# Both parts of the feed-forward weight operands alternate element by element in SBUF

## The chip, the cores and the metric

The kernel runs on one core of one Trainium2 chip. The metric is the device time of one execution in microseconds. Shown are three runs of the kernel before, and one profiled execution of it.

## What is computed

One layer of a conditioned transformer, 64 sequences of 128 tokens, width 512, 16 heads, feed-forward width 2048, all in float32:

```python
scale, shift = split(silu(sin_emb(timestep)) @ W_ada + b_ada)
x = ln(src) * (1 + scale) + shift
q, k, v = (x @ Wq + bq), (x @ Wk + bk), (x @ Wv + bv)
scores = where(mask, -inf, (q / sqrt(32)) @ k.T + attention_bias)
x = x + (softmax(scores) @ v) @ Wo + bo
h = ln(x) * g2 + beta2
out = x + gelu2(h @ W1 + b1) @ W2 + b2          # gelu2(x) = x * sigmoid(1.702 x)
```

## The kernel before

The program has three parts that follow each other: a setup, attention (two sequences at a time), and the feed-forward part, `feed_part`. The change touches the last one and the class `Weights` that prepares its weights.

**Products in two parts.** TensorE multiplies float32 numbers in one pass when they are rounded to its own format (`F32R`). To keep precision every operand is held as two such numbers, a high part h (the rounded value) and a low part l (what is left). A product is then three matmuls, `three` (lines 1598 to 1601): h with h, h with l, l with h. For each of them the loaded operand (128 columns, the "stationary" one) is loaded anew, also where two matmuls in a row use the same one. So each matmul has one weight load, and the load runs while the matmul ahead of it still streams its moving operand.

**Fewer products.** The feed-forward matrices are multiplied block by block with Strassen's scheme in Winograd's form: of a 2 x 2 split of each operand seven combinations are formed ("factors": three raw blocks and four sums), and seven products take the place of eight. `FACTOR` says which factor of one operand meets which of the other.

**Two halves.** The 64 sequences are worked on in 16 groups of four. The first half, `up`, goes through all groups and multiplies by W1; its result goes to DRAM (`gated`). The second half, `down`, goes through all groups again and multiplies by W2. In either half a group has 8 units (j), each with 7 products of 2 pieces of 3 matmuls, 42 matmuls with 256 moving columns. In `up` the loaded operand is a factor of W1, a slice of 128 of the 256 columns in `wc`, and the moving one is a factor of the activations, `T` (T0 and T1 by turns). In `down` the loaded operand is a factor of the activations, in `gs` (gs0 and gs1 by turns of units), and the moving one is a factor of W2, in `wc`. `up` has in its units 0 and 2 also transposes of the next group (line 246).

**Who writes what.** The tile `wc` is [128, 8 units, 2 parts, 7 factors, 256 columns]: each of its 8 places holds W1's unit m first, and W2's unit m later (units m of 0 to 7 are W1's, of 8 to 15 W2's; `AT` gives the place). `gs` is [128, 2 parts, 7 factors, 256]. ACT writes the high parts ("high", line 325 for `wc`, line 1432 for `gs`), three raw factors in one instruction (768 columns) and four sums in another (1024); DVE writes the low parts ("low", lines 330 and 1556): it subtracts the high part, which it reads, from the number itself. Before the change the 256 high parts of a factor lie next to each other, and the low parts 7 x 256 elements further on. `T` is written likewise (line 274).

**Order.** Each engine runs a program of its own, written out in order, with semaphores between them. For `down`: the high of unit k + 2 waits until TensorE has finished unit k, whose buffer it takes; the low waits for the high; TensorE's unit k + 2 waits for its lows (`s_ready`), the first three of its products for the raw ones alone. In each group's last unit DVE and ACT also drain the seven sums from PSUM (lines 1572 and 1438).

**Places in SBUF.** The tensors are allotted one after the other. `T0`, `T1`, `gs0`, `gs1` and attention's wq, wk, wv and wo start at multiples of 128 bytes of a partition; `wc` starts 32 bytes past one, `gu` and `s1p`, which follow it, too. Attention's xT, and cT start 64 bytes past one. Every slice that TensorE loads or moves starts a multiple of 512 bytes after the start of its tensor (`cT`, and `xT` as loaded operand, included).

Of the kernel before, what the change touches and what calls it, by code (L numbers as in the profile page):

```python
# [20 lines left out]
F32 = mybir.dt.float32  # L21
F32R = mybir.dt.float32r
I32 = mybir.dt.int32
U8 = mybir.dt.uint8
ACT = mybir.ActivationFunctionType
ALU = mybir.AluOpType

P = 128
# [151 lines left out]
class SecondNorm:  # L180
# [79 lines left out]
    def sums(self, pool, n, e, parts=range(4)):  # L260
        at_least(pool, self.xt_copied, n * 4 + (e * 2 + 2))
        combine(pool, slot(slots(self.turned(n, e))), B_TYPE, self.t_part, n * 2 + e, self.t_sums, parts)
# [12 lines left out]
                          self.T[u][:, 0, ops, e, :].bitcast(F32), ALU.subtract).then_inc(self.t_ready, 1)  # L275


class Weights:

    AT = (3, 4, 5, 6, 7, 1, 0, 2)  # L280
# [32 lines left out]
    def of(self, m, piece):  # L313
        raw = self.raw[self.place(m)]
        return raw[1] if piece else raw[0][:, 1:4, :]

    def sums(self, pool, m):
        at_least(pool, self.raw_in[self.place(m)], self.arrived(m))
        combine(pool, slot(self.raw[self.place(m)]), A_TYPE if m < self.units else B_TYPE, self.w_part, m, self.w_sums)

    def high(self, act, m, piece):
        at_least(act, self.raw_in[self.place(m)], self.arrived(m))
        if piece:
            at_least(act, self.w_sums, m + 1)
        act.activation(self.wc[:, self.AT[m % self.units], 0, (RAW, COMBINED)[piece], :], self.of(m, piece), ACT.Copy).then_inc(self.w_hi, 1)

    def low(self, dve, m, piece):
        at_least(dve, self.w_hi, 2 * m + piece + 1)
        ops, at = (RAW, COMBINED)[piece], self.AT[m % self.units]
        dve.tensor_tensor(self.wc[:, at, 1, ops, :], self.of(m, piece), self.wc[:, at, 0, ops, :].bitcast(F32),  # L330
                          ALU.subtract).then_inc(self.w_ready, 1)


# [756 lines left out]
def feed_part(nc, block, hold, d, norm, weights, places, resid, gated, psX, out):  # L1090
# [6 lines left out]
    with ExitStack() as ctx:  # L1097
# [266 lines left out]
        def _(act):  # L1364
# [60 lines left out]
            def high(k, s, piece):  # L1425
                t, ops = columns(k, s), (RAW, COMBINED)[piece]
                if piece:
                    at_least(act, s_sums, k + 1)
                else:
                    at_least(act, g_in[s], ((k - s) // 4 + 1) * 2 * DMA)  # L1430
                    at_least(act, acc_done, (k - 1) * 7)
                act.activation(gs[s % 2][:, 0, ops, :], t[:, ops.start + 1:ops.stop + 1, :], ACT.Copy).then_inc(s_hi, 1)  # L1432

            def drain(n):
                for m, i in enumerate(COPY_ORDER):
# [20 lines left out]
        def _(dve):  # L1456
# [96 lines left out]
            def low(k, s, piece):  # L1553
                t, ops = columns(k, s), (RAW, COMBINED)[piece]
                at_least(dve, s_hi, 2 * k + (piece + 1))
                dve.tensor_tensor(gs[s % 2][:, 1, ops, :], t[:, ops.start + 1:ops.stop + 1, :],  # L1556
                                  gs[s % 2][:, 0, ops, :].bitcast(F32), ALU.subtract).then_inc(s_ready, 1)

            def drain(n, u, m):

# [34 lines left out]
        @block.tensor  # L1595
        def _(pe):
            def three(out_ap, stat, moving, start, stop):
                (sh, sl), (mh, ml) = stat, moving
                pe.matmul(out_ap, sh, mh, start=start, stop=False)  # L1599
                pe.matmul(out_ap, sh, ml, start=False, stop=False)  # L1600
                return pe.matmul(out_ap, sl, mh, start=False, stop=stop)  # L1601

            def product(i, j, u):
                a, b = FACTOR[i]
                for e in range(2):
                    last = three(psU[i][:, 0:H], [wc[:, weights.AT[j], h, a, e * P:(e + 1) * P] for h in range(2)],
                                 [T[u][:, h, b, e, :] for h in range(2)], e == 0, e == 1)
                last.then_inc(up_done, 1)

            def up(n, j, u, first):  # L1610
                k = n * J + j
                freed = {1: (p5_copied, k), 6: (u2_ready, k), 7: (u3_ready, k), 5: (p1_copied, k + 1),
                         2: (c11_ready, k), 4: (c21_ready, k), 3: (c12_ready, k)}
                for i in UP_ORDER:
                    if i in (1, 6):
                        if first:
                            pe.wait_ge(weights.w_ready, 2 * j + (1 if i == 1 else 2))
                        if j == 0:
                            at_least(pe, norm.t_ready, n * 4 + (3 if i == 1 else 4))
                    at_least(pe, *freed[i])  # L1620
                    if first and j == 0 and i == 3:
                        pe.wait_ge(norm.rows_ready, B)
                    if i == 2 and has(n, 1) and j in turns_at(first):
                        for half in range(2):
                            norm.transpose(pe, n + 1, turns_at(first).index(j), half)
                    product(i, j, u)

            def before_down():
                pass

            def down(n, j, u, first):
                k = n * J + j
                if first:
                    pe.wait_ge(weights.w_ready, 2 * J + 2 * j + 2)
                    if j == 0:
                        freed = {4: (u2_ready, K), 6: (u3_ready, K), 7: (p5_copied, K), 5: (c11_ready, K), 3: (c21_ready, K)}
                for i in ACC_ORDER:
                    if i == 1:
                        at_least(pe, s_ready, 2 * k + 1)
                    if i == 6:  # L1640
                        at_least(pe, s_ready, 2 * k + 2)
                    if j == 0:
                        if not first:
                            if i in DRAIN_ORDER:
                                at_least(pe, drained, (n - 1) * 5 + (DRAIN_ORDER.index(i) + 1))
                            else:
                                at_least(pe, copied, (n - 1) * 2 + (COPY_ORDER.index(i) + 1))
                        elif i in freed:
                            pe.wait_ge(*freed[i])
                    a, b = FACTOR[i]  # L1650
                    for half in range(2):
                        last = three(acc[i][:, half * H:(half + 1) * H], [gs[j % 2][:, h, a, half * P:(half + 1) * P] for h in range(2)],
                                     [wc[:, weights.AT[j], h, b, :] for h in range(2)], j == 0 and half == 0, j == J - 1 and half == 1)
                    last.then_inc(acc_done, 1)

            run(pe, up, down, before_down)


def layer(nc, d, out):
# [7 lines left out]
    with ExitStack() as hold, nc.Block() as block, ExitStack() as whole:  # L1667
# [29 lines left out]
        rd = at_once(*((f"rd{i}", [P, 4, DM], F32) for i in range(2)))  # L1697
        shared("zone", [P, 12288])
        second = SecondNorm(nc, whole, hold, resid, ident, turn, 4, d["W1"].shape[1], r0, r, hTf, [T0, T1])
        wc, gu, s1p = at_once(("wc", [P, 8, 2, 7, 2 * P], F32R), ("gu", [P, 4, 4, 2 * P], F32), ("s1p", [P, 2, 2 * P], F32))  # L1700
        halves = gu[:, :, :, :].rearrange("p (s t) q n -> p s (t q) n", s=2)
        places = (gu, s1p, (p1c, p5c), rd, [gs0, gs1], [gbuf0, halves[:, 1, :, :], halves[:, 0, :, :], gbuf1], gbuf_x,
                  [t[:, :, :] for t in (c1, e2, e4, u2d, u3d, e5)], b2_bc)
# [42 lines left out]
```

## Time and profile before

| | |
|---|---|
| timed runs, us | 2445.57, 2448.05, 2451.18; median 2448.05 |
| span of the profiled execution, us | 2446.8 |
| mean granted TensorE clock | 0.990 |
| setup and attention, us from the start | 0 to about 1080 |
| first half of the feed-forward part | about 1080 to 1745 |
| second half of the feed-forward part | about 1780 to the end |

The span is that of the one execution that the profiler recorded, from its first to its last instruction; the profile gives no other time for it. PE is TensorE's matmuls, PEld its weight loads, DVE VectorE, ACT ScalarE, POOL GpSimd, SP the engine that issues the DMAs. A matmul's recorded duration is its passage through the array, and the next one starts long before it ends; how fast a stream of matmuls runs is read from their starts. "PEclk" is the granted clock of TensorE, 1.00 being the level of 2.4 GHz and 0.50 that of 1.2 GHz.

### The profile page before, as it was taken

Reading aid. Unit: us, or ns where it says so; the run is one execution under the profiler, and the core shown is the slowest. Engines: PE = TensorE matmul, PEld = TensorE weight load, DVE = VectorE, ACT = ScalarE, POOL = GpSimd, SP = SyncE. Lnnn points to the kernel's source line nnn. Section 1 sums busy time; section 2 is a strip of 40 time slices with the busy share of each in tenths; the row PEclk is TensorE's granted clock in tenths of the full one; section 3 lists DMA queues with packets and bytes.
Section 4 is the critical chain, followed back from the end, with each engine's and each line's share of the span. In section 5 each row is a group of like instructions: output and inputs, shape, how many; then the busy total and the mean of one; then the engine's idle time right before and its main releaser. Section 6 shows DMA issues by size and latency. Waiting matters only on the chain.

```text
span 2446.8 us, 61264 instructions
## 1 busy us (share of the span) xinstructions
PE 2363.3 (97%) x21034; PEld 2225.6 (91%) x21034; DVE 1740.3 (71%) x2864; ACT 1323.8 (54%) x3663; POOL 1833.0 (75%) x1787
## 2 busy tenths in 40 slices
PE   5999999999999999978999999999979999999998
PEld 3888888888888888868999999999979999999998
DVE  5777777777777777676666667675577677676766
ACT  2666666666666666665555555555443334333432
POOL 3777777777777777778777777777897676767775
PEclk9999999999999999999999999999999999999999
DMA  7344444444444444323434343433465555656563
GB/s 241 115 131 139 136 141 140 139 128 126 134 136 140 141 140 145 101 92 118 164 135 162 146 152 146 152 146 147 164 207 174 188 188 181 190 171 192 173 195 125
DMA packets 289442, 372.13 MB, mean 152 GB/s; under 512 B 29072, under 2 KB 203280, under 8 KB 289232
## 3 DMA queue, kind: packets, MB, share of 16 engines
q1 hardware_dynamic: 289232, 369.44, 46.4%
q8 instruction: 118, 1.93, 0.3%
q14 instruction: 92, 0.75, 0.1%
HBM read 251.68 MB, written 117.70 MB: 151 GB/s over the span
## 4 chain that ended last, share of the span: by engine, by line
PE 90%; POOL 3%; DVE 3%; issue 2%; DMA 1%; ACT 1%; SPq 0%; DVEq 0%; POOLq 0%; ACTq 0%
PE up L1601 14%; PE up L1599 14%; PE up L1600 14%; PE psD L956 5%; PE turn L956 5%; PE psD L958 5%; PE psD L957 5%; PE turn L958 5%; PE turn L957 5%; PE psS L985 4%; PE psS L971 3%; PE psC L995 3%; PE turn L1599 2%; PE turn L1600 2%; PE turn L1601 2%
## 5 line engine op out<-in xcount | busy, mean ns | idle before, releaser
L1599 PE MATMUL up<-T,wc 128*128 128x256 f32 x1792 | 512.3, 286 | 14.1 <-DVE gu L1473 7.8
L1601 PE MATMUL up<-T,wc 128*128 128x256 f32 x1792 | 508.5, 284 | 0.0
L1600 PE MATMUL up<-T,wc 128*128 128x256 f32 x1792 | 506.1, 282 | 0.0
L628 POOL TENSOR_TENSOR s<-s,rinv 128x512 f32<-128x512 f32 x254 | 265.0, 1044 | 221.6 <-DVE rinv L823 221.5
L744 ACT ACTIVATE s<-s,nmx 128x128 f32<-128x128 f32 x1024 | 396.2, 394 | 7.4 <-issue 4.3
L1599 PE MATMUL up<-wc,gs 128*128 128x256 f32 x1280 | 360.9, 282 | 2.3 <-DVE gs L1556 2.3
L1600 PE MATMUL up<-wc,gs 128*128 128x256 f32 x1280 | 360.5, 282 | 0.0
L1601 PE MATMUL up<-wc,gs 128*128 128x256 f32 x1280 | 360.4, 282 | 0.0
L1599 PEld LDWEIGHTS up<-T,wc 128*128 128x128 f32 x1792 | 340.1, 190 | 17.9 <-DVE gu L1473 9.0
L688 POOL TENSOR_TENSOR bias<-bias,mneg 128x512 f32<-128x512 f32 x256 | 335.5, 1334 | 11.2 <-DVE mneg L828 11.2
L1600 PEld LDWEIGHTS up<-T,wc 128*128 128x128 f32 x1792 | 341.6, 191 | 0.0
L1601 PEld LDWEIGHTS up<-T,wc 128*128 128x128 f32 x1792 | 338.2, 189 | 0.0
L1556 DVE TENSOR_TENSOR gs<-gbuf,gs 128x768 fp32r<-128x768 f32 (+1 forms) x128 | 197.3, 1566 | 103.1 <-ACT gs L1432 103.1
L1556 DVE TENSOR_TENSOR gs<-gu,gs 128x768 fp32r<-128x768 f32 x126 | 198.4, 1609 | 83.7 <-ACT gs L1432 83.7
L1599 PEld LDWEIGHTS up<-wc,gs 128*128 128x128 f32 x1280 | 242.8, 190 | 3.0 <-DVE gs L1556 3.0
L1600 PEld LDWEIGHTS up<-wc,gs 128*128 128x128 f32 x1280 | 242.7, 190 | 0.0
L1601 PEld LDWEIGHTS up<-wc,gs 128*128 128x128 f32 x1280 | 242.6, 190 | 0.0
L1432 ACT ACTIVATE gs<-gbuf 128x768 fp32r<-128x768 f32 (+1 forms) x128 | 115.3, 945 | 199.9 <-PE up L1601 188.9
L1432 ACT ACTIVATE gs<-gu 128x768 fp32r<-128x768 f32 x126 | 113.4, 946 | 186.7 <-PE up L1601 177.3
L1279 POOL TENSOR_TENSOR gu<-gu,p5c 128x256 f32<-128x256 f32 x128 | 101.4, 793 | 130.9 <-ACT p5c L1373 107.9
L744 ACT ACTIVATION_READ_ACCUMULATOR s<-s,nmx 128x1 f32 x1024 | 198.6, 194 | 0.0
L812 DVE TENSOR_TENSOR s<-psS,bias 128x512 f32<-128x512 f32 x256 | 168.1, 677 | 19.5 <-PE psS L971 19.3
(221 smaller groups left out, 6964.6 us busy)
## 6 DMA issues: line engine op xcount, KB each, us to landing
bias<-in_bias SPq DMA_DIRECT2D x128, 512.0 KB, 5.4
gated<-gu SPq DMA_DIRECT2D x128, 512.0 KB, 2.6
adab<-ada_rows SPq DMA_DIRECT2D x64, 512.0 KB, 5.4
gbuf<-gated SPq DMA_DIRECT2D x64, 512.0 KB, 3.9
gu<-gated SPq DMA_DIRECT2D x63, 512.0 KB, 3.8
xin<-in_x SPq DMA_DIRECT2D x32, 512.0 KB, 5.0
resid<-rout SPq DMA_DIRECT2D x64, 256.0 KB, 2.0
r<-resid SPq DMA_DIRECT2D x16, 1024.0 KB, 6.1
```

The source lines that it names most:

```text
L628: eng.tensor_tensor(s[:, b, heads, :], s[:, b, heads, :], rinv[:, b, heads].unsqueeze(2).to_broadcast([P, HG, S]), ALU.mult).then_inc(done, 1)
L688: pool.tensor_tensor(bias[:, b, heads, :], bias[:, b, heads, :], mneg[:, b, :].unsqueeze(1).to_broadcast([P, HG, S]), ALU.add).then_inc(bi ...
L744: last = act.activation(s[:, b, h, :], s[:, b, h, :], ACT.Exp, bias=nmx[:, b, h:h + 1], accum_out=sums[:, b, h:h + 1])
L812: dve.tensor_tensor(s[:, b, heads, :], psS[g][:, :, :], bias[:, b, heads, :], ALU.add).then_inc(score_ready, 1)
L956: pe.matmul(out, sh, mh, start=start, stop=False)
L957: pe.matmul(out, sh, ml, start=False, stop=False)
L958: return pe.matmul(out, sl, mh, start=False, stop=stop)
L1432: act.activation(gs[s % 2][:, 0, ops, :], t[:, ops.start + 1:ops.stop + 1, :], ACT.Copy).then_inc(s_hi, 1)
L1556: dve.tensor_tensor(gs[s % 2][:, 1, ops, :], t[:, ops.start + 1:ops.stop + 1, :], gs[s % 2][:, 0, ops, :].bitcast(F32), ALU.subtract).then ...
L1599: pe.matmul(out_ap, sh, mh, start=start, stop=False)
L1600: pe.matmul(out_ap, sh, ml, start=False, stop=False)
L1601: return pe.matmul(out_ap, sl, mh, start=False, stop=stop)
```

## The change

A view `paired` of a tile with two parts lays its elements in another order: for each factor the high and the low part of column 0, then of column 1, and so on. A factor's 256 high parts then stand two elements apart, with the low parts between them, in the same 2048 bytes. W1's units in `wc` are written and loaded through it (`factors`), W2's units in `wc` stay as they were; `gs` is written and loaded through it, `T` stays. Ahead of `wc` eight floats (32 bytes) are left free, so that `wc`, `gu` and `s1p` start 64 bytes past a multiple of 128. No instruction and no semaphore is added or dropped, and the order on each engine is the same.

```diff
+def paired(t):
+    flat = t.rearrange("p h a n -> p (h a n)")
+    return flat.rearrange("p (a n h) -> p h a n", a=t.shape[2], h=2)

 class Weights:
+    def factors(self, m):
+        t = self.wc[:, self.AT[m % self.units], :, :, :]
+        return paired(t) if m < self.units else t
...
     def high(self, act, m, piece):
...
-        act.activation(self.wc[:, self.AT[m % self.units], 0, (RAW, COMBINED)[piece], :], self.of(m, piece), ACT.Copy).then_inc(self.w_hi, 1)
+        act.activation(self.factors(m)[:, 0, (RAW, COMBINED)[piece], :], self.of(m, piece), ACT.Copy).then_inc(self.w_hi, 1)
...
     def low(self, dve, m, piece):
         at_least(dve, self.w_hi, 2 * m + piece + 1)
-        ops, at = (RAW, COMBINED)[piece], self.AT[m % self.units]
-        dve.tensor_tensor(self.wc[:, at, 1, ops, :], self.of(m, piece), self.wc[:, at, 0, ops, :].bitcast(F32),
+        ops, t = (RAW, COMBINED)[piece], self.factors(m)
+        dve.tensor_tensor(t[:, 1, ops, :], self.of(m, piece), t[:, 0, ops, :].bitcast(F32),
                           ALU.subtract).then_inc(self.w_ready, 1)
...
             def high(k, s, piece):
-                act.activation(gs[s % 2][:, 0, ops, :], t[:, ops.start + 1:ops.stop + 1, :], ACT.Copy).then_inc(s_hi, 1)
+                act.activation(paired(gs[s % 2][:, :, :, :])[:, 0, ops, :], t[:, ops.start + 1:ops.stop + 1, :], ACT.Copy).then_inc(s_hi, 1)
...
             def low(k, s, piece):
-                dve.tensor_tensor(gs[s % 2][:, 1, ops, :], t[:, ops.start + 1:ops.stop + 1, :],
-                                  gs[s % 2][:, 0, ops, :].bitcast(F32), ALU.subtract).then_inc(s_ready, 1)
+                split_g = paired(gs[s % 2][:, :, :, :])
+                dve.tensor_tensor(split_g[:, 1, ops, :], t[:, ops.start + 1:ops.stop + 1, :],
+                                  split_g[:, 0, ops, :].bitcast(F32), ALU.subtract).then_inc(s_ready, 1)
...
             def product(i, j, u):
-                    last = three(psU[i][:, 0:H], [wc[:, weights.AT[j], h, a, e * P:(e + 1) * P] for h in range(2)],
+                    last = three(psU[i][:, 0:H], [weights.factors(j)[:, h, a, e * P:(e + 1) * P] for h in range(2)],
                                  [T[u][:, h, b, e, :] for h in range(2)], e == 0, e == 1)
...
             def down(n, j, u, first):
-                        last = three(acc[i][:, half * H:(half + 1) * H], [gs[j % 2][:, h, a, half * P:(half + 1) * P] for h in range(2)],
+                        last = three(acc[i][:, half * H:(half + 1) * H], [paired(gs[j % 2][:, :, :, :])[:, h, a, half * P:(half + 1) * P] for h in range(2)],
                                      [wc[:, weights.AT[j], h, b, :] for h in range(2)], j == 0 and half == 0, j == J - 1 and half == 1)
...
-        wc, gu, s1p = at_once(("wc", [P, 8, 2, 7, 2 * P], F32R), ("gu", [P, 4, 4, 2 * P], F32), ("s1p", [P, 2, 2 * P], F32))
+        _, wc, gu, s1p = at_once(("ahead_wc", [P, 8], F32), ("wc", [P, 8, 2, 7, 2 * P], F32R), ("gu", [P, 4, 4, 2 * P], F32), ("s1p", [P, 2, 2 * P], F32))
```

## Rows read from the trace of the kernel before

**Rows 1.** The page: the chain that ended last, by engine and by line.
```profile
PE 90%; POOL 3%; DVE 3%; issue 2%; DMA 1%; ACT 1%; SPq 0%; DVEq 0%; POOLq 0%; ACTq 0%
PE up L1601 14%; PE up L1599 14%; PE up L1600 14%; PE psD L956 5%; PE turn L956 5%; PE psD L958 5%; PE psD L957 5%; PE turn L958 5%; PE turn L957 5%; PE psS L985 4%; PE psS L971 3%; PE psC L995 3%; PE turn L1599 2%; PE turn L1600 2%; PE turn L1601 2%
```

**Rows 2.** Busy time by stretch; the header names the columns; first up, then down.
```profile
core 0: us, PE busy (x) PEld busy (x) DVE busy (x) ACT busy (x) POOL busy (x), PEclk, DMA share, GB/s
1246.00:1271.00 25.00, 25.00 (x211) 25.00 (x210) 19.20 (x40) 14.52 (x27) 20.57 (x26) 1.00 0.46 173
...
1960.00:2390.00 430.00, 430.00 (x3626) 430.00 (x3625) 303.32 (x223) 164.85 (x193) 313.51 (x260) 1.00 0.59 184
```

**Rows 3.** All waits of TensorE from 1140 to 1740 us.
```profile
engine line waited for: us in total, times, longest us
PE turn L246 <- DVE r L226: 0.9, 1, 0.9
PE up L1599 <- DVE T L274: 0.8, 1, 0.8
PE up L1599 <- ACT p1c L1368: 0.3, 1, 0.3
```

**Rows 4.** TensorE in order of time, up: start us, us of one, what.
```profile
1250.11 0.29 PE L1601 MATMUL up<-T,wc 128*128 128x256 f32 x1
...
1250.83 0.29 PE L1601 MATMUL up<-T,wc 128*128 128x256 f32 x1
```

**Rows 5.** Groups of instructions, TensorE: count | busy us, mean ns | idle before.
```profile
L1601 PE MATMUL up<-T,wc 128*128 128x256 f32 x1792 | 508.5, 284 | 0.0
...
L1600 PE MATMUL up<-wc,gs 128*128 128x256 f32 x1280 | 360.5, 282 | 0.0
...
L1601 PE MATMUL turn<-wc,gs 128*128 128x256 f32 x512 | 144.6, 282 | 0.0
```

**Rows 6.** Weight loads in order of time: eight of a run of transposes, and the next.
```profile
701.86 0.89 PEld L985 LDWEIGHTS psS<-ident,s 128*128 128x128 f32 x8
702.72 0.19 PEld L956 LDWEIGHTS psD<-xT_hi,wk_hi 128*128 128x128 f32 x1
```

**Rows 7.** TensorE in order of time, attention's projections of k, 256 columns.
```profile
702.95 0.28 PE L957 MATMUL psD<-xT_lo,wk_hi 128*128 128x256 f32 x1
...
704.13 0.28 PE L958 MATMUL psD<-xT_hi,wk_lo 128*128 128x256 f32 x1
...
706.05 0.28 PE L958 MATMUL turn<-xT_hi,wk_lo 128*128 128x256 f32 x1
...
707.75 0.28 PE L958 MATMUL psD<-xT_hi,wk_lo 128*128 128x256 f32 x1
```

**Rows 8.** The same view, attention's output projection, 512 columns.
```profile
713.98 0.39 PE L958 MATMUL psD<-wo_hi,cT_lo 128*128 128x512 f32 x1
...
715.38 0.39 PE L958 MATMUL psD<-wo_hi,cT_lo 128*128 128x512 f32 x1
```

**Rows 9.** Down at the lower granted clock: the stretch, and two starts, five matmuls apart.
```profile
1810.00:1813.00 3.00, 3.00 (x16) 3.00 (x16) 3.00 (x3) 0.52 (x1) 3.00 (x3) 0.50 0.98 329
...
1811.19 0.41 PE L1600 MATMUL up<-wc,gs 128*128 128x256 f32 x1
...
1812.26 0.41 PE L1599 MATMUL up<-wc,gs 128*128 128x256 f32 x1
```

**Rows 10.** The writers, 1840 to 2390 us (min/median/max ns, or busy us, mean); W1's lows last.
```profile
L1556 DVE TENSOR_TENSOR gs<-gu,gs x112: 946/1600/2322, 1840.0 to 2384.3; 128x768 fp32r<-128x768 f32 x56, 128x1024 fp32r<-128x1024 f32 x56
L1556 DVE TENSOR_TENSOR gs<-gbuf,gs x109: 957/1441/2315, 1849.9 to 2388.2; 128x768 fp32r<-128x768 f32 x55, 128x1024 fp32r<-128x1024 f32 x54
...
L1572 DVE TENSOR_TENSOR part_u<-up,part_c 128x512 f32<-128x512 f32 x13 | 9.0, 692 | 0.5
...
L1432 ACT ACTIVATE gs<-gu 128x1024 fp32r<-128x1024 f32 x111 | 99.8, 946 | 162.3 <-PE up L1601 162.3
...
L330 DVE TENSOR_TENSOR wc<-raw_d,wc x4: 945/1423/1753, 1083.3 to 1121.6; 128x768 fp32r<-128x768 f32 x2, 128x1024 fp32r<-128x1024 f32 x2
```

## The prediction

> **What bounds the kernel now.** I read the chain of work that ended last first: 90% of the span is TensorE, and the three lines of the helper that issues the feed-forward products stand ahead of all others [rows 1]. Then the busy time by stretch: in a stretch of the first half of the feed-forward stage (the products with W1, "up" from here on) and in one of the second half (with W2, "down") TensorE is busy 100% of the time at a granted clock of 1.00, while POOL, the next, has 82% and 73%, and DVE 77% and 71% [rows 2]. Third, who made TensorE wait: in the 600 us from 1140 to 1740 the waits add up to 2.0 us [rows 3], and from 1840 to 2440 the same view lists none. So for some 1,200 of 2,447 us the time is a count of matmuls times their spacing, and nothing else.
>
> The spacing is in the order of time. The column "us" of a matmul (0.28) is a latency; what counts is start to start. In up six matmuls take 0.72 us, 120.0 ns each [rows 4]. In down 430 us hold 3626 matmul records, some two of them cut by the edges of the stretch, so 118.7 ns each [rows 2]. A moving operand of 256 columns at 2.4 GHz needs 106.7 ns. So 13.3 ns (up) and 12.0 ns (down) of each are lost to something, with no wait in the profile. The counts are 1792 x 3 matmuls in up and (1280 + 512) x 3 in down, 5376 each, 336 per group of four batches [rows 5]. In the first group of either half other engines pace TensorE, so I reckon with 15 groups, 5040 matmuls, on either side.
>
> What is lost? Each matmul has a weight load of its own, which runs during the matmul ahead of it. The rows give four facts.
> - The weight load alone is quick enough: in a run of transposes, whose moving operand is only 128 columns, eight loads start within 0.86 us, 108 ns each [rows 6]. That is a floor for any product that loads 128 columns, and it is below 120.
> - The same shape (128 columns loaded, 256 moved) costs other amounts elsewhere: in attention's projections of k sixteen starts in a row lie 1.70 us apart, 113.3 ns each, and eleven in another product 1.18 us, 118 ns [rows 7]. There the loaded operand and the moving one start 64 bytes apart modulo 128 (worked out from the sizes of the tensors allotted ahead of them); in the feed-forward part they are 32 apart.
> - The loss grows with the columns moved: with 512 columns (213.3 ns at 2.4 GHz) seven starts in a row lie 1.40 us apart, 233 ns each, 20 lost [rows 8]. So it is not a fixed price per load or per instruction.
> - At the granted clock of 0.50, which is the 1.2 GHz level, the spacing of the down products is 213 ns [rows 9], and 256 columns at 1.2 GHz are 213.3 ns: nothing is lost at all. There the moving operand advances 1024 bytes a partition in 213 ns, 4.8 bytes a ns. A load of 512 bytes in at most 108 ns advances at 4.7 or more. The two read SBUF at about one pace there; at 2.4 GHz the moving operand goes twice as fast as the load.
>
> I read these as two reading streams of TensorE that get into each other's way in SBUF when they slip past each other, more or less often by where each starts.
>
> **The change part by part.** No instruction is added, dropped or moved on any engine, and no semaphore changes. Three things do.
>
> *The step of the loads.* Every feed-forward load (the W1 factors in up, gs in down) now reads every second float, 1024 bytes instead of 512. If it keeps its 108 ns, it advances as fast as the moving operand at 2.4 GHz, which is the relation that lost nothing at the lower clock. No row of the trace has a load with a step, so the price has to be bounded. From below: the floor of the load itself, 108 to 109 ns [rows 6]. From above, if the change works at all: the better of the two levels that the same shape has in attention, 113.3 [rows 7]. Between them I take 111 ns. The gain is 5040 x (120.0 - 111) = 45.4 us in up and 5040 x (118.7 - 111) = 38.8 us in down, 84 us together. At 109 it is 55.4 + 48.9 = 104 us, at 113.3 it is 33.8 + 27.2 = 61 us.
>
> *The place.* Eight floats ahead of wc move it from 32 to 64 bytes past a multiple of 128, and gu and s1p with it. T and gs stay at a multiple of 128. So in both halves the loaded and the moving operand now start 64 apart, as in attention. If the step did nothing and only the place counted, the spacing would be somewhere from 113.3 to 118 [rows 7]: 5040 x (2.0 + 0.7) = 14 us to 61 us of gain. This is not added; it lies on the way to the first sum.
>
> *The writers.* ACT's highs and DVE's lows write (and DVE reads back) with the step. A high takes 946 ns, two to a unit of 42 matmuls (4.98 us), and ACT is busy 165 of 430 us [rows 2, 10]: doubled, it would still be hidden. A low takes 946 to 2322 ns today, as POOL runs beside it or not, 1.6 us on average [rows 10], so two are 3.2 of 4.98 us. They are hidden by DVE's idle time, and by the double buffer gs: a low has the whole unit of the other buffer. With units of 42 x 111 = 4.66 us DVE has 4.66 - 0.43 = 4.23 us for two lows (the five drains of each eighth unit take 5 x 0.69 us, 0.43 a unit [rows 10]), so they may grow by a third before TensorE waits. No row shows a stepped operand on DVE; I take no change, since such an instruction handles one element after another in either layout, and the spread that is there today comes from POOL. The W1 factors are written in the first group of up only; sixteen lows of 0.9 to 1.8 us [rows 10] shift that group by a few us either way.
>
> What is late next, when TensorE runs 7% faster? POOL: 82% busy in up now [rows 2], 89% then; still hidden. The DMA share in down, 0.59 now, becomes 0.63.
>
> The profiled span is 2446.8 us, 1.2 us under the median of 2448.05 of the timed runs; I take the 84 us off the median: **2364 us**.
>
> **The rivals.**
>
> *The lines count, not the pace (slower).* A load with the step touches twice the bytes. If each piece that it touches takes a fixed time from the moving stream whatever the phase, the loss doubles: 5040 x (13.3 + 12.0) = 127 us, 2575 us. For it speaks that the loss at 2.4 GHz is there wherever a load runs beside a moving operand, whatever the distance. Against it speaks the 213 ns at the lower clock, where as many pieces of load cost nothing [rows 9], and 20 ns at 512 columns for the same load that costs 7 to 13 at 256. It decides as soon as the loss exceeds 13.3 and 12.0 ns; a half-way lock, with more pieces but fewer meetings, would end between 2455 and 2575. Worse would be a load that itself slows: every ns of spacing above today's is 10.1 us, and a load at half its rate (216 ns) would set the pace alone, near 3430. The Trainium skill ("SBUF — State Buffer", section on the DMA port swizzle, note on cachelines) says that SBUF is read in lines of 16 bytes and that full rate needs at least two hits per line. A step of two floats leaves just two, so by that rule the load keeps its rate; no row here shows it.
>
> *The two streams are independent (same).* Then step and place do nothing to the spacing, the 12 to 13 ns come from elsewhere in the engine, and the time stays at 2448. Against it: the same shape at 113.3, 118 and 120 [rows 4, 7], in places that differ in little but the addresses. For it: these differ also in their neighbours and in the PSUM bank. The Trainium skill ("TensorE: Matmul & The Clock Gate", section "Step-by-step: what each phase is for") says that TensorE has two independent read ports, so that loading the next weights takes no read bandwidth from the running matmul. By that rule it is this rival; the rows at three levels speak against it.
>
> *DVE becomes the bound (slower).* If a stepped low took twice its time, two would be 6.4 us of a unit of 4.98: with the drains 6.8, so some 1.85 us more on 120 units, 2670 us. It decides from lows of about 2.3 us in down at today's spacing. Nothing in the trace speaks for it.
>
> **How the numbers follow.** Forecast (spacing 109 to 115 in both halves): 0.58. Gain from the place alone or in one half only, 2390 to 2440: 0.06. Independent streams, 2448: 0.13. Lines count or a half-way lock, 2455 to 2575: 0.15. DVE the bound, or a slower load, 2600 and up: 0.08. So faster by over 0.2% (4.9 us, about what a measurement of this kernel can tell) 0.64, within 0.2% 0.13, slower 0.23. The forecast's own range is 2338 (109 ns, and a few us of the first groups) to 2395. Eight in ten reach from 2338 over the unchanged time into the mild part of the slower cases: to 2475.
>
> **What would show it.** Right: starts 0.11 us apart in up and down, and 336 matmuls of a group in 37 to 38 us; DVE's lows still at about 1.6 us; no waits of TensorE in the middle of either half; attention, transposes and projections unchanged. Wrong: spacing at 0.12 (independent streams), at 0.13 (lines count), over 0.2 (slow loads), or spacing at 0.11 with idle time of TensorE ahead of the first product of a unit, released by the lows (DVE). If up and down come out apart, the place matters more than the pace, since the step is the same in both.

## The result and the profile after

The changed kernel takes 2459.94 us, median of five runs (2456.53 to 2461.59), against 2448.05 before: a ratio of 1.0048, with a 95% interval of 1.0033 to 1.0063. It is slower by half a per cent. The forecast was 84 us faster. In the later rounds 41 runs of the kernel before took 2441.0 to 2461.6 us, median 2449.9: the difference shows on the medians, and single runs of the two overlap.

The line numbers of the changed kernel are shifted: `three` is L1611 to L1613, the highs of `gs` are L1443, its lows L1568, attention's products L967 to L969. First the two stretches of [rows 2], busy time of each engine (PE, PEld, DVE, ACT, POOL), granted clock, DMA share and GB/s; up, then down:

```profile
1246.00:1271.00 25.00, 25.00 (x211) 25.00 (x211) 14.53 (x30) 15.03 (x29) 20.66 (x26) 1.00 0.42 156
1960.00:2390.00 430.00, 430.00 (x3586) 430.00 (x3585) 297.34 (x226) 177.11 (x193) 309.23 (x255) 1.00 0.58 183
```

TensorE is as full as before. In up the same 211 records lie in 25 us; in down 3586 in 430 us instead of 3626, which is 120.0 ns a matmul instead of 118.7. TensorE in order of time in up (start, us of one, what), the answer to [rows 4]:

```profile
1250.16 0.28 PE L1613 MATMUL up<-T,wc 128*128 128x256 f32 x1
...
1250.88 0.28 PE L1613 MATMUL up<-T,wc 128*128 128x256 f32 x1
```

Six matmuls in 0.72 us, 120.0 ns, not the 111 of the forecast. Next, all waits of TensorE from 1140 to 1740 us (total, count, longest), which answer to [rows 3]; from 1840 to 2440 the view is empty, as before:

```profile
PE up L1611 <- ACT p1c L1379: 2.6, 2, 2.3
PE turn L246 <- DVE r L226: 0.9, 1, 0.9
PE up L1611 <- DVE T L274: 0.7, 1, 0.7
```

No writer holds TensorE up, so the spacing is not a wait that moved. Last the page's groups (count, busy us, mean ns, idle before): W1's loads, gs's loads, ACT's highs and DVE's lows.

```profile
L1611 PEld LDWEIGHTS up<-T,wc 128*128 128x128 f32 x1792 | 356.9, 199 | 16.6 <-DVE gu L1484 7.7
...
L1568 DVE TENSOR_TENSOR gs<-gu,gs 128x768 fp32r<-128x768 f32 x126 | 198.4, 1608 | 88.1 <-ACT gs L1443 87.6
L1611 PEld LDWEIGHTS up<-wc,gs 128*128 128x128 f32 x1280 | 250.1, 195 | 2.5 <-DVE gs L1568 2.5
...
L1443 ACT ACTIVATE gs<-gu 128x768 fp32r<-128x768 f32 x126 | 123.5, 1033 | 180.5 <-PE up L1613 170.7
```

The same groups of loads in the page of before:

```profile
L1599 PEld LDWEIGHTS up<-T,wc 128*128 128x128 f32 x1792 | 340.1, 190 | 17.9 <-DVE gu L1473 9.0
...
L1599 PEld LDWEIGHTS up<-wc,gs 128*128 128x128 f32 x1280 | 242.8, 190 | 3.0 <-DVE gs L1556 3.0
```

A stepped load is recorded 5 to 9 ns longer (190 to 195 and 199). A high went from 946 ns [rows 10] to 1033, a low stayed at 1.6 us.

**Where the 13.0 us of the two spans (2446.8, 2459.8) went**, by the starts of the first matmul of each group in the two traces:

| us | before | after | difference |
|---|---|---|---|
| start to the first product of up | 1080.6 | 1088.5 | +7.9 |
| up, groups 1 to 15 | 638.4 | 638.1 | -0.3 |
| end of up to the end of down's first group | 58.2 | 56.7 | -1.5 |
| down, groups 1 to 15 | 598.0 | 604.7 | +6.7 |

The first group of up adds 0.2. (Before the change up ends at 1780.6 us, and not at about 1745 as the table ahead of the prediction has it.)

The first line is attention, whose code and addresses the change leaves alone. Its projections with 256 columns have two levels, 113.3 and 118 [rows 7]. In stretches of 50 us the spacing of those of q and k is 114.5 to 115.1 ns on average all through the trace before, from 100 us on; in the trace after it starts so, goes over to 117.8 between 300 and 350 us, and stays there to about 950. The stretch from 540 to 1030 us, all attention (columns as above), first before, then after:

```profile
540.00:1030.00 490.00, 487.38 (x4830) 430.92 (x4829) 376.63 (x727) 324.18 (x1272) 374.65 (x324) 1.00 0.44 133
```

```profile
540.00:1030.00 490.00, 487.59 (x4783) 432.12 (x4782) 374.28 (x724) 319.32 (x1254) 370.54 (x320) 1.00 0.44 132
```

One per cent fewer matmuls in the same time. Among eight profiles the feed-forward part starts between 1080.1 and 1088.7 us. Place (below), which has no step, goes over at the same point as the changed kernel; place_both, with the same addresses modulo 256 in attention, never does. So the trace accounts for some 7 us of the measured 11.9 by the change; the rest has the size of attention's two levels, and whether the change has a hand in it is open.

### The profile page after: what moved, and what is told of

It is laid out like the page before. It is cut to its first block, busy times and chain, and to the rows that moved or that the text cites. A ratio compares the mean times of both kernels' runs of the same rounds, so it can differ in the third digit from the quotient of the medians.

```text
span 2459.8 us, 61264 instructions
## 1 busy us (share of the span) xinstructions
PE 2377.5 (97%) x21034; PEld 2240.7 (91%) x21034; DVE 1739.1 (71%) x2864; ACT 1344.4 (55%) x3663; POOL 1840.3 (75%) x1787
## 4 chain that ended last, share of the span: by engine, by line
PE 90%; POOL 3%; DVE 2%; issue 1%; DMA 1%; ACT 1%; SPq 0%; DVEq 0%; POOLq 0%; ACTq 0%
PE up L1613 14%; PE up L1612 14%; PE up L1611 14%; PE psD L967 5%; PE turn L967 5%; PE psD L969 5%; PE psD L968 5%; PE turn L969 5%; PE turn L968 5%; PE psS L996 4%; PE psS L982 3%; PE psC L1006 3%; PE turn L1613 2%; PE turn L1612 2%; PE turn L1611 2%; PE turn L136 1%
## 5 line engine op out<-in xcount | busy, mean ns | idle before, releaser
L1611 PE MATMUL up<-T,wc 128*128 128x256 f32 x1792 | 514.6, 287 | 12.9 <-DVE gu L1484 6.5
L1613 PE MATMUL up<-T,wc 128*128 128x256 f32 x1792 | 509.5, 284 | 0.0
L1611 PEld LDWEIGHTS up<-T,wc 128*128 128x128 f32 x1792 | 356.9, 199 | 16.6 <-DVE gu L1484 7.7
L1613 PE MATMUL up<-wc,gs 128*128 128x256 f32 x1280 | 362.4, 283 | 0.0
L1611 PE MATMUL up<-wc,gs 128*128 128x256 f32 x1280 | 359.3, 281 | 2.1 <-DVE gs L1568 2.1
L1612 PEld LDWEIGHTS up<-T,wc 128*128 128x128 f32 x1792 | 357.2, 199 | 0.0
L1613 PEld LDWEIGHTS up<-T,wc 128*128 128x128 f32 x1792 | 357.1, 199 | 0.0
L1568 DVE TENSOR_TENSOR gs<-gbuf,gs 128x768 fp32r<-128x768 f32 (+1 forms) x128 | 196.5, 1557 | 105.9 <-ACT gs L1443 104.2
L1568 DVE TENSOR_TENSOR gs<-gu,gs 128x768 fp32r<-128x768 f32 x126 | 198.4, 1608 | 88.1 <-ACT gs L1443 87.6
L1611 PEld LDWEIGHTS up<-wc,gs 128*128 128x128 f32 x1280 | 250.1, 195 | 2.5 <-DVE gs L1568 2.5
L1612 PEld LDWEIGHTS up<-wc,gs 128*128 128x128 f32 x1280 | 248.9, 194 | 0.0
L1613 PEld LDWEIGHTS up<-wc,gs 128*128 128x128 f32 x1280 | 247.6, 193 | 0.0
L1443 ACT ACTIVATE gs<-gbuf 128x768 fp32r<-128x768 f32 (+1 forms) x128 | 125.5, 1033 | 192.7 <-PE up L1613 183.5
L1443 ACT ACTIVATE gs<-gu 128x768 fp32r<-128x768 f32 x126 | 123.5, 1033 | 180.5 <-PE up L1613 170.7
```

Of the source, the lines that this page charges most:

```text
L1443: act.activation(paired(gs[s % 2][:, :, :, :])[:, 0, ops, :], t[:, ops.start + 1:ops.stop + 1, :], ACT.Copy).then_inc(s_hi, 1)
L1568: dve.tensor_tensor(split_g[:, 1, ops, :], t[:, ops.start + 1:ops.stop + 1, :], split_g[:, 0, ops, :].bitcast(F32), ALU.subtract).then_inc ...
```

## The experiments

The change has two parts, the step of the loads (every second float) and the place of `wc`. The expectations name the theories by letters. At first: A, two reading streams of TensorE meet in SBUF, and place and step set how often; B, they are independent; C, the place does the harm and the step nothing; D, other engines and DMA traffic take the pace. After the first runs: E, the step makes the load itself slower; later F, the distance of the two starts modulo 256 sets the spacing.

### place: the 32 bytes alone, no step

```diff
-        wc, gu, s1p = at_once(("wc", ...
+        _, wc, gu, s1p = at_once(("ahead_wc", [P, 8], F32), ("wc", ...
```

> The kernel before with wc, gu and s1p moved by 32 bytes, to 64 bytes past a multiple of 128; loads in steps of one. In the changed kernel both halves run at 120.0 ns a matmul (120.0 and 118.7 before). Theory A (two reading streams of TensorE meet in SBUF, and place and step set how often): the place alone gives the 113.3 to 118 ns of attention in at least one half, 15 to 60 us faster than before, and it is the step that costs them again. Theory B (the streams are independent; 120 comes from elsewhere): 118.7 to 120.0 in both halves, within 8 us of before. Theory C (the place does the harm, the step nothing): 120.0 in both halves, as in the changed kernel.

Measured: 2418.64 us, ratio to before 0.9878 (0.9849 to 0.9907). The two stretches:

```profile
1246.00:1271.00 25.00, 25.00 (x215) 25.00 (x214) 15.64 (x33) 14.50 (x29) 21.65 (x28) 1.00 0.41 151
1960.00:2390.00 430.00, 430.00 (x3797) 430.00 (x3796) 307.18 (x236) 173.14 (x203) 360.60 (x272) 1.00 0.62 194
```

In down 430 us hold 3797 matmuls, 113.3 ns each; in up, unit for unit, they are 117.8 apart. So this part of the change is worth 29 us by itself. By the starts in its trace (groups 1 to 15) up is 9.6 us shorter than before and down 26.9, and up begins 8.1 us later, since attention goes over to 117.8. Its ten runs took 2413 to 2439 us, eight of them up to 2420. Eight unused floats do it, with every instruction as it was, so the spacing hangs on addresses, against theories B and C.

### step: the step alone, wc left 32 bytes past

```diff
-        _, wc, gu, s1p = at_once(("ahead_wc", [P, 8], F32), ("wc", ...
+        wc, gu, s1p = at_once(("wc", ...
```

> The changed kernel with wc at its old place, 32 bytes past a multiple of 128; loads in steps of two. Theory A: a spacing other than 120.0 in at least one half, lower or higher, since the two streams now stay 32 bytes apart and not 64. Theory B: 118.7 to 120.0 in both halves. If the step is what slows down's products from 118.7 to 120.0, they show 120.0 here as well, and the time is 5 to 9 us over before.

Measured: 2465.36 us, ratio 1.0069 (1.0043 to 1.0095).

```profile
1246.00:1271.00 25.00, 25.00 (x211) 25.00 (x210) 15.68 (x34) 14.31 (x28) 21.14 (x27) 1.00 0.44 165
1960.00:2390.00 430.00, 430.00 (x3566) 430.00 (x3565) 292.87 (x225) 177.19 (x192) 290.54 (x255) 1.00 0.58 180
```

120.0 ns in up, 120.65 in down. The time is 14 to 17 us over before (2451.5 in the same round, 2448.05 in the first), more than the 5 to 9 expected; by the trace 10.0 of them are in down and 5.8 in attention. With a step the place does next to nothing: 120.0 to 120.7 at either. So the step costs, and takes away what the place would give.

### step_up and step_down: the step in one half only

The place is kept in both. In step_up the three uses of `paired` on `gs` are taken out:

```diff
-                        last = three(..., [paired(gs[j % 2][:, :, :, :])[:, h, a, ...
+                        last = three(..., [gs[j % 2][:, h, a, ...
```

In step_down W1's factors are as they were:

```diff
-        return paired(t) if m < self.units else t
+        return t
```

> The changed kernel with the step in up alone: W1's factors alternate, gs keeps its two parts apart; place 64. With the place alone up ran at 117.8 ns and down at 113.3; with place and step both at 120.0. Theory E (the step makes the load itself slower, 118 ns with 64 moving columns against 111.7, and so sets the pace whatever the place): up 120.0, down 113.3; 5040 x 2.2 = 11 us over the place alone, near 2430. Theory A in its first form (the step changes only how often the streams meet, and the halves influence each other no more than before): up 120.0 and down 113.3 as well. If down is not at 113.3 here, the spacing hangs on the state in which a half starts, and not on the layout alone.

> The changed kernel with the step in down alone: gs alternates, W1's factors keep their parts apart; place 64. Theory E: up 117.8, down 120.0; 5040 x 6.7 = 34 us over the place alone, near 2452, and so no different from before. The highs on ACT go from 946 to some 1033 ns, as in the changed kernel, and TensorE waits for none of them.

Measured: step_up 2428.21 us, ratio 0.9937 (0.9908 to 0.9966); step_down 2451.1 us, ratio 1.0009 (0.9995 to 1.0022). The two stretches, step_up first:

```profile
1246.00:1271.00 25.00, 25.00 (x211) 25.00 (x210) 16.94 (x38) 14.42 (x27) 21.32 (x27) 1.00 0.48 173
1960.00:2390.00 430.00, 430.00 (x3796) 430.00 (x3796) 305.76 (x238) 172.97 (x203) 369.61 (x272) 1.00 0.61 193
```

```profile
1246.00:1271.00 25.00, 25.00 (x215) 25.00 (x214) 15.88 (x35) 14.53 (x29) 21.64 (x28) 1.00 0.44 161
1960.00:2390.00 430.00, 430.00 (x3586) 430.00 (x3585) 299.98 (x222) 176.27 (x190) 306.55 (x258) 1.00 0.58 182
```

Each half goes by its own loads: 211 or 215 records in up, 3586 or 3796 in down. Against place, the step costs 9.6 us in up and 32.5 in down, 42.1 together; after against place is 41.3. By the starts in the traces (groups 1 to 15), without attention, it is 11.4 us in up (628.8 to 640.2) and 33.6 in down (571.1 to 604.7). The two add up, and nothing else is needed for the difference.

### series_alone and series_beside_dma: the spacing by itself

These compute nothing of the layer. TensorE runs series of 36 matmuls with the loaded and the moving operand at chosen places and steps; the second kernel loads 250 times 512 KB from DRAM beside it.

```diff
-BESIDE = 0
+BESIDE = 250
```

> No layer is computed: only series of 36 products with nothing else running, the operands float32r from the input bias, in the address pattern of up. They vary the loaded operand's start modulo 128, its step (1 to 4), the moving operand's start, and the moving columns (64 to 512). Theory A: at 256 columns the spacing depends on start and step, 109 at the best, over 120 at the worst; a step of two is worst where the starts agree. Theory B: one spacing for all starts, 109 to 120. Theory D (other engines and DMAs on SBUF take the time): 109 or less for all starts and steps 1 and 2, since nothing else runs. The series by columns show whether the spacing grows smoothly or in jumps.

> The same series while loads of 512 KB from DRAM into another tile run all the time. Theories A and B: the same spacings as without the loads, to 1 ns. Theory D: 4 to 13 ns more than without them.

Measured: as long as the loads ran, to about 410 us, with 305 GB/s and more, the spacings agree within 0.1 ns with those of series_alone. These are all series with 256 and 512 columns and a step of one or two; the later ones had no traffic in either kernel. For these products the DMA theory falls. With 256 columns and the moving operand at 0, the spacing by the bytes that the loaded one starts past a multiple of 128 (the last 24 spacings of a series, mean of two series):

| bytes | 0 | 16 | 32 | 48 | 64 | 80 | 96 | 112 |
|---|---|---|---|---|---|---|---|---|
| step one, ns | 120.0 | 118.3 | 118.3 | 117.8 | 113.3 | 118.7 | 117.3 | 120.0 |
| step two, ns | 120.0 | 118.7 | 120.0 | 121.6 | 120.0 | 118.1 | 120.8 | 120.8 |

In steps of 16 bytes, step one has one low, 113.3 at 64; step two has none. The series also give the spacings of the whole kernels, with nothing else running: by the distance of the two starts modulo 256 (see place_192) step one has 120.0 at 160 and 117.3 to 118.7 at 96 (before: 120.0 in up, 118.7 in down), and step two has 120.0 at 192 and at 64 (after: 120.0 and 120.0), 119.8 at 160 and 120.8 at 96 (step: 120.0 and 120.65). With step one at 64 and other numbers of moving columns it is 111.7 from 128 to 224 columns, 120.0 at 264 and 133.3 at 288. Longer steps with 256 columns, TensorE in order of time in series_alone (start, us of all, what, count): two series of step three, then one of step four, with the short matmuls between.

```profile
565.75 6.50 PE L71 MATMUL ps<-mv,ld 128*128 128x256 f32 x36
572.09 0.53 PE L78 MATMUL ps<-mv,ld 128*128 128x64 f32 x4
572.46 6.50 PE L71 MATMUL ps<-mv,ld 128*128 128x256 f32 x36
578.79 0.42 PE L78 MATMUL ps<-mv,ld 128*128 128x64 f32 x3
579.04 8.65 PE L71 MATMUL ps<-mv,ld 128*128 128x256 f32 x36
587.53 0.53 PE L78 MATMUL ps<-mv,ld 128*128 128x64 f32 x4
```

36 starts take 6.34 us with step three and 8.49 with step four; the last 24 spacings of each are 173.3 and 233.3 ns. So the load, not the stream of 256 columns, sets the pace there.

### series_ways and series_fine: the load alone, the lower clock, and which distance counts

The same kind of kernel, with the distances between parts and pieces of up and down, 42 matmuls to a series as in a unit, and each place up to four times.

```diff
+SERIES = [..., ('up', 64, 1, 0, 256, 42, 4), ..., ('up', 192, 1, 0, 256, 42, 4), ...
+WAYS = {'up': (7168, 512, 14336, 1024), 'down': (7168, 512, 7168, 0)}
```

> No layer is computed: series of 42 products with nothing else running, now with the exact distances between the addresses of up and of down, four repeats of each from different phases (eight or nine matmuls of 128 columns ahead, with or without one of 64). Theory A: places 64 apart modulo 128 run at 113.3 or 117.8, others at 117 to 120, as the full kernels do in up and down; which of the two levels a series gets hangs on its start. Theory E: with 64 moving columns, which leave the load alone, 111.7 ns at step one, 117.7 at two, 173 at three, 233 at four; with 256 columns and a step of two no place comes below 117.7. At the granted clock of 0.50 the last series (step one, 64 columns) tells whether a load keeps its 112 ns there (then my reading of the 213 ns stands) or takes 213 (then the load alone explained them).

> No layer is computed: series of products with nothing else running. Theory F: distances of 64 modulo 256 give 113.3 and the distances around it, in steps of 4 bytes, more than that, with 117 to 120 from 16 bytes off; of the sixteen pairs of starts at multiples of 64 the pairs at distance 0 give 120, at 64 113.3 and at 192 117.8. Theory E: with 64 moving columns at the granted clock of 1.00 a load of step one takes 111.7 ns and one of step two 117.7 to 118.5 at any place, three 173 and four 233.

TensorE in order of time in series_ways: the loaded operand 0, 64 and 192 bytes past the moving one with step one, then 64 with step two; each with the start of the short ones that follow.

```profile
43.99 5.26 PE L73 MATMUL ps<-mv,ld 128*128 128x256 f32 x42
49.09 1.00 PE L80 MATMUL ps<-mv,ld 128*128 128x128 f32 x8
...
139.97 4.99 PE L73 MATMUL ps<-mv,ld 128*128 128x256 f32 x42
144.79 1.00 PE L80 MATMUL ps<-mv,ld 128*128 128x128 f32 x8
...
426.14 5.16 PE L73 MATMUL ps<-mv,ld 128*128 128x256 f32 x42
431.14 1.00 PE L80 MATMUL ps<-mv,ld 128*128 128x128 f32 x8
...
663.46 5.26 PE L73 MATMUL ps<-mv,ld 128*128 128x256 f32 x42
668.55 1.00 PE L80 MATMUL ps<-mv,ld 128*128 128x128 f32 x8
```

From start to start 5.10, 4.82, 5.00 and 5.09 us; less a first spacing of 0.17 or 0.18, and over 41: 120.2, 113.4, 117.8 and 119.8 ns (to 0.3 ns, as the starts are rounded). So 64 and 192 differ, and 320 gives what 64 gives (113.6 to 113.9): the distance counts modulo 256, not 128 as I had it. Over all sixteen pairs of multiples of 64 (series_fine): distance 0 always 120.0; 128 from 118.6 to 120; 192 gave 117.8 in fifteen of sixteen series, once 113.3; 64 gave 113.3 or 117.8. With the pairs (64, 0) and (192, 128) it was 113.3 each time; with (128, 64) and (0, 192) either, and the same place could give both in two series in a row. So the distance alone does not fix the spacing.

Two results of series_fine go against theory F or limit it. In steps of 4 bytes 64 is not the only low place: 52 settled at 113.3 in both series, 76 and 88 in one of two, with 117.4 to 119.4 at 56 and 60 between them. And with 512 moving columns the order is another: 227 to 228 ns at distance 0, 229 at 192, 233 at 64 and 128.

Then the load alone, with only 64 columns moved so that it sets the pace (series_fine, granted clock 1.00): step one, then step two.

```profile
703.54 2.81 PE L73 MATMUL ps<-mv,ld 128*128 128x64 f32 x24
...
732.13 2.96 PE L73 MATMUL ps<-mv,ld 128*128 128x64 f32 x24
```

From start to start that is 111.7 and 117.8 ns; it is 111.7 at all three places with step one whose series lie wholly at that clock, 117.8 to 118.4 at four places with step two, and 173.3 and 233.4 with steps of three and four. **This settles the step**: a load with a step of two cannot keep 111.7 or 113.3; alone it needs 118, more than the low level.

And at the lower clock: busy time by stretch of series_ways, step one and 64 columns, and of series_alone, step two and 128 columns (PE, PEld, ACT, POOL, granted clock, DMA share, GB/s).

```profile
860.00:880.00 20.00, 20.00 (x96) 20.00 (x95) 0.00 (x0) 0.00 (x0) 0.50 0.00 1
```

```profile
520.00:525.00 5.00, 5.00 (x25) 5.00 (x25) 0.00 (x0) 0.00 (x0) 0.50 0.00 0
```

Start to start both are 213.3 ns, with only 64 and 128 columns to move. At the clock of 0.50 the load by itself takes 213 ns, with or without the step. A step of three takes 213.3 there too, and one of four 233 to 237, about what it takes at 1.00 (series_alone and series_beside_dma, 128 columns). So what a long step costs does not follow the clock, and what a plain load costs does.

### place_192: the other distance in either half

```diff
-        wc, gu, s1p = at_once(("wc", ...
+        _, wc, gu, s1p = at_once(("ahead_wc", [P, 40], F32), ("wc", ...
```

By the distance of the loaded ahead of the moving operand modulo 256, up went from 32 - 128 = 160 (before) to 64 - 128 = 192 (place), and down from 128 - 32 = 96 to 128 - 64 = 64. With `wc` at 192 the two halves change places: 64 in up, 192 in down.

> The kernel before with wc 160 bytes further on, 192 bytes past a multiple of 256, and no step. T and gs start 128 past one. The series gave 113.3 ns where the loaded operand starts 64 bytes ahead of the moving one modulo 256, and 117.8 where it starts 192 ahead. Theory F (that distance modulo 256 sets the spacing): the two halves change over against the place 64: up, loaded wc 192 - 128 = 64 ahead, at 113.3, and down, loaded gs 128 - 192 = 192 ahead, at 117.8; the sum is that of the place alone, near 2419. Theory A in its first form (64 apart modulo 128, and a half falls into one of two states by its start): no such exchange; up stays at 117.8 and down at 113.3, as with the place 64.

Measured: 2435.4 us, ratio 0.9944 (0.992 to 0.9969), 16 us over the 2419 expected. Two stretches of up, each within one group (8 and 14), and down:

```profile
1457.00:1480.00 23.00, 23.00 (x197) 23.00 (x196) 17.61 (x38) 14.52 (x27) 18.71 (x24) 1.00 0.51 186
1704.00:1727.00 23.00, 23.00 (x205) 23.00 (x204) 14.29 (x29) 14.31 (x27) 19.97 (x25) 1.00 0.34 129
1960.00:2390.00 430.00, 430.00 (x3654) 430.00 (x3653) 310.37 (x229) 167.07 (x196) 321.07 (x261) 1.00 0.59 185
```

Down has 3654 records, 117.7 ns, as expected of 192. Up did only partly as expected: by the starts 117.8 in most groups (197 records in 23 us), and 113.3 in parts of groups 0, 1 and 3 and from group 14 into group 15 (205 records). A distance of 64 allows the low level; it does not ensure it.

### place_both: a distance of 64 in both halves, no step

```diff
-        T1, = at_once(("T1", ...
+        _, T1 = at_once(("ahead_T1", [P, 32], F32), ("T1", ...
...
-        raw2_0, raw2_1, gs0, ... = at_once(eight("raw2_0"), eight("raw2_1"), ("gs0", ...
+        raw2_0, raw2_1, _, gs0, ... = at_once(eight("raw2_0"), eight("raw2_1"), ("ahead_gs0", [P, 32], F32), ("gs0", ...
...
+        _, wc, gu, s1p = at_once(("ahead_wc", [P, 8], F32), ("wc", ...
```

(T0 and T1 at a multiple of 256, `wc` 64 and `gs` 128 past one, by a few pads that keep attention's operands where they were modulo 256.)

> No step; wc 64 bytes past a multiple of 256 as in the changed kernel, T0 and T1 moved to a multiple of 256, gs0 and gs1 kept 128 past one, attention's operands where they were modulo 256. Theory F: the loaded operand is 64 ahead of the moving one in both halves, so 113.3 ns in both: 5040 x (117.8 - 113.3) = 22 us under the place alone, near 2396, and 52 us under before. If up stays at 117.8, the state at its start decides, and not the distance.

Measured: 2411.35 us, ratio 0.9867 (0.9811 to 0.9923), with place the best of all; the intervals of the two overlap. Expected were 2396; the four runs took 2407.6 to 2433.1. Three stretches: a unit 1 of up, units 3 to 7 of the same group, down.

```profile
1357.00:1361.50 4.50, 4.50 (x43) 4.50 (x41) 2.06 (x5) 2.73 (x6) 1.83 (x3) 1.00 0.37 146
1367.50:1397.00 29.50, 29.50 (x253) 29.50 (x253) 23.03 (x48) 17.54 (x33) 23.94 (x30) 1.00 0.45 165
```

```profile
1960.00:2390.00 430.00, 430.00 (x3796) 430.00 (x3795) 300.92 (x237) 172.49 (x202) 360.79 (x269) 1.00 0.59 188
```

Down is at 113.3. Up missed: by the starts the 42 products of unit 1 take 4.76 us (113.3 ns each), but from the transposes of unit 2 to the end of the group a unit takes 4.95 us (117.8). After the transposes ahead of it a run of products takes the one level or the other and keeps it. What decides is open; the two levels at one distance are also what attention shows.

## Why the prediction was wrong, step by step

**The failed term** is "if it keeps its 108 ns", and with it the 111 ns and the 45.4 + 38.8 us. The load does not keep it: alone it goes from 111.7 to 118 ns with a step of two. The floor of 108 from eight loads in a row [rows 6] was itself too low. Those load for transposes, and the trace before records them with 141 ns each where a product's load has 190:

```profile
L985 PEld LDWEIGHTS psS<-ident,s 128*128 128x128 f32 x1024 | 114.5, 141 | 4.4 <-POOL s L628 2.4 <-issue 0.2
```

By these records they are another kind of load, so their 108 ns could not stand for a product's. In series of 24 and 36 a product's load needs 111.7, so 111 was reached in no layout. The product's spacing ends at 120.0 in both halves. In up that is what it was (0.3 us gained of the 45.4 expected), in down 1.3 ns worse: 5040 x 1.3 = 6.6 us, and the trace has +6.7.

How much a step costs can be estimated from the series. 128 floats with a step of three span 1536 bytes and take 173.3 ns, with four 2048 bytes and 233.4: 0.113 and 0.114 ns a byte. For the 1024 bytes of a step of two that gives 116 to 117, and 118 was measured; for 512 bytes it would be 58, and there another limit, 111.7, holds. A step of two lies just past the corner, by some 5%. The Trainium skill ("SBUF — State Buffer", section on the DMA port swizzle, note on cachelines) has two hits on a line of 16 bytes as enough for full rate; by that rule the load keeps its rate, as the forecast took it. The runs differ: with two hits the load alone is 5% slower, and that 5% decided.

**The inference behind it** failed too. I read the 213 ns at the granted clock of 0.50 [rows 9] as two streams at one pace that lose nothing, and took from it that a faster-advancing load would be harmless at 2.4 GHz. But at 0.50 the load alone takes 213 ns, with 64 columns moved beside it; the spacing there could not be shorter, whatever the streams do to each other. One row with two explanations, the stream's 213.3 ns and the load's, carried the whole forecast.

**The place** was named rightly ("64 apart, as in attention", 14 to 61 us): place measured 29 us. Its rule was wrong in the modulus. With the new place up stands at 192 modulo 256 and not at 64, and reached 117.8 in place; down stands at 64 and reached 113.3. But I put the place as something that "lies on the way" to the larger gain. It was the useful half of the change, and the step took it back.

**The writers** were right: highs 9% longer and hidden, lows unchanged, no wait of TensorE in down. Nothing came late, since nothing became faster. That attention would stay unchanged held for its code, not for its time, as the first section says.

**The rivals.** "Independent streams" gave a time near, for a wrong reason, and the prediction's own sign for it, a spacing of 0.12, came true: that sign does not tell it from a slower load. Eight floats of padding change the spacing by 5.3 ns in down, so the spacing does hang on where the two reads stand. The two independent read ports of the Trainium skill ("TensorE: Matmul & The Clock Gate", section "Step-by-step: what each phase is for") would leave the spacing alone, and here the runs differ: 118.7 and 113.3 ns for the same instructions. "DVE the bound" did not happen. "The lines count" came nearest, in its mild half (from 2455), and with its sentence on a load that itself slows. Of its two mechanisms only that one was seen by itself. That the time comes out so near the old one, and inside the wide range to 2475, is luck: the place gives 29 us and the step takes 41. That the stepped product ends at 120.0 and not at the load's 118 shows that the two still cost each other something; how is not settled.

**Still open**: what sets the level, 113.3 or 117.8, at a distance of 64; what makes the stepped product 2 ns longer than its load; and how much of the measured 11.9 us is attention's level. None was tried further.

## What to carry to other kernels

Where TensorE is full and each matmul has its own load, measure the spacing start to start and compare it with the load's own time, from a series with few moving columns, before the layout is changed; at the lower clock the load's time is another one, so no inference goes across. For float32 operands of 128 and 256 columns, try a few bytes of padding first, so that the loaded operand starts 64 bytes past the moving one modulo 256; here that gave 113.3 ns throughout down and in part of up, and with 512 columns it was no gain (233 ns against 227 to 228 at distance 0). A step in a loaded operand is not free even at two elements, and can take back what the place gives.

## What the runs showed of the hardware that was not expected

- Loads of 128 float32 columns follow each other in 111.7 ns at a granted clock of 1.00 and in 213.3 at 0.50. A step of two, three and four makes 118, 173 and 233 of it at 1.00; at 0.50 a step of two or three costs nothing, and one of four 233 to 237 in all.
- With nothing but the starts of the two operands changed, the spacing of 256-column products goes from 113.3 to 120.0 ns; the distance modulo 256 bytes decides most of it, and 305 GB/s of DMA traffic beside it changes it by less than 0.1 ns.
- Two levels, 113.3 and 117.8, can hold at one and the same place, each for a whole run of products.
